# One-hots of the three merges in four operations, weights in groups of node rows, and GpSimd normalising in the third merge

### What is the reference?

```python
def gat_layer(h, W, a_src, a_dst, src, dst, concat):
    hp = (h @ W.T).reshape(n, nh, nf)
    e = leaky_relu((hp[src] * a_src).sum(-1) + (hp[dst] * a_dst).sum(-1), 0.2)
    ex = jnp.exp(e - segment_max(e, dst)[dst])
    alpha = ex / (segment_sum(ex, dst)[dst] + 1e-16)
    return segment_sum(hp[src] * alpha[..., None], dst)
def dot_attention(h, ...):                      # third graph layer
    q, k, v = split(h @ W_qkv + b_qkv)
    score = einsum('ehd,ehd->eh', q[dst], k[src]) * SCALE
    attn = softmax of score over the edges of each dst
    h_new = segment_sum(attn[:, :, None] * v[src], dst)
    h_out = jnp.transpose(h_new, (0, 2, 1)).reshape(n, DIM)
    return (h_out + h) @ W_out + b_out
x = x + gat_layer(relu(gat_layer(_layernorm(x), ...)), ...)
x = x + moe0(_layernorm(x))
x = x + dot_attention(_layernorm(x), ...)
x = x + moe1(_layernorm(x))
```

### What does the change do?

The last batch gathers 4 tiles instead of 10, since only those hold edges (`LAST`). In the third layer's batches the five additions of the batch before are moved (`DONE`): none between the score reductions, one ahead of the first scan, three after the second, one after the differences. In the merges all one-hots are kept (25 windows, 2 halves) and made in four operations, two before the heads' maxima and two after the heads are weighted. 25 windows are summed and evicted instead of 26. The weights are worked out in three groups of windows (0 to 10, 10 to 20, 20 to 25). In the third merge GpSimd makes the normalised input, stored in the order of heads, and adds it to the attention's sum; `Wout` is loaded in the matching order of rows by eight transfers; the products get four PSUM buffers instead of two, and the parts two pairs of buffers.

```diff
+LAST = (NT2 + NW - 1) * S - (NB - 1) * G
-            DONE = (2, 3, 3, 4, 4) if dots else (0, 1, 2, 3, 4)
+            DONE = (0, 1, 1, 4, 5) if dots else (0, 1, 2, 3, 4)
-                    over(pool, 0, NB, K, gather)
+                    over(pool, 0, NB - 1, K, gather)
+                    gather(NB - 1, (NB - 1) % K, (NB - 1) // K, LAST)
-                        dve.wait_ge(s_rows[k], r * (16 * G) + 16 * G)
+                        dve.wait_ge(s_rows[k], r * (16 * G) + 16 * count)
...
-                            if j >= 2:
-                                pe.wait_ge(s_eo, j - 1)
+                            if j >= 4:
+                                pe.wait_ge(s_eo, j - 3)
                             for c in range(KC):
-                                last = mm(p_o[j % 2][0:W, 0:D], to[j % 2][:, c, 0:W], wo[:, c, :],
+                                last = mm(p_o[j % 4][0:W, 0:D], to[j % 2][:, c, 0:W], wo[:, c, :],
...
-                            sp.dma_start(wo[:], t["Wout"].rearrange("(c p) o -> p c o", p=128)).then_inc(s_old, 16)
+                            by_head = t["Wout"].rearrange("(d h) o -> h d o", h=H)
+                            for h in range(H):
+                                at = h * (D // H)
+                                sp.dma_start(wo[at % 128:at % 128 + D // H, at // 128, :], by_head[h]).then_inc(s_old, 16)
...
                 def _(pool):
                     if l == 2:
-                        pool.wait_ge(s_old, 32)
+                        for j in range(NW):
+                            g.tensor_scalar(z[:, j, :].rearrange("p (h d) -> p d h", h=H),
+                                            xcur[:, j, :].rearrange("p (d h) -> p d h", h=H),
+                                            mean[:, j:j + 1], rstd[:, j:j + 1], ALU.subtract, ALU.mult).then_inc(s_ln, 1)
+                        pool.wait_ge(s_old, 16 * (1 + H))
                         for c in range(0, NW, 5):
                             pool.wait_ge(s_ln, c + 5)
                             g.tensor_tensor(xcur[:, c:c + 5, :], xcur[:, c:c + 5, :],
                                             bo[:].unsqueeze(1).to_broadcast([W, 5, D]), ALU.add).then_inc(s_bias, 5)
+                        for c in range(0, NW, 5):
+                            pool.wait_ge(s_part, c + 5)
+                            g.tensor_tensor(z[:, c:c + 5, :], z[:, c:c + 5, :], (part, more)[c // 5 % 2][0][:], ALU.add
+                                            ).then_inc(s_row, 5)
...
-                    with pe.Fori(0, NV // 2) as i:
-                        for k in range(2):
-                            pe.wait_ge(s_oh, i * 2 + k + 1)
-                            pe.wait_ge(s_ev, i * 2 + k + 1)
-                            for c in range(PC):
-                                last = mm(p_w[k][:, 0:RW], oh[:, k, c, :], hrows[:, c, :],
+                    for w in range(NW):
+                        if w in (0, 10):
+                            pe.wait_ge(s_oh, 1 + (w > 0))
+                        pe.wait_ge(s_ev, w + 1)
+                        for c in range(PC):
+                            last = mm(p_w[w % 2][0:W, 0:RW], oh[:, w, c, :], hrows[:, c, :],
...
-                    if l == 2:
-                        attention_input(0, 12)
                     act.wait_ge(s_hx, 1)
                     a.activation(hr[:], hx[:], ACT.Exp, scale=scale).then_inc(s_hr, 1)
...
+                    evict(0, 14)
+                    exponentials(0)
+                    evict(14, NW)
+                    exponentials(1)
+                    exponentials(2)
...
+                    def one_hots(lo, hi):
+                        for c in range(PC):
+                            last = v.tensor_tensor(oh[:, lo:hi, c, :],
+                                                   iota_row[0:PQ, 0:W].unsqueeze(1).to_broadcast([PQ, hi - lo, W]),
+                                                   hw[:, c, lo:hi].unsqueeze(2).to_broadcast([PQ, hi - lo, W]),
+                                                   ALU.is_equal)
+                        last.then_inc(s_oh, 1)
+                    dve.wait_ge(s_iota, 1)
+                    for c in range(PC):
+                        v.tensor_scalar(hw[:, c, :], winof[:], hdst[:, c:c + 1], -1.0, ALU.subtract, ALU.mult)
+                    v.drain()
+                    one_hots(0, 10)
                     dve.wait_ge(s_r, 1)
...
-                    with dve.Fori(0, NV // 2) as i:
-                        for k in range(2):
-                            dve.wait_ge(s_p, i * 2 + k + 1)
-                            for c in range(PC):
-                                last = v.tensor_scalar(oh[:, k, c, :], iota_row[0:PQ, 0:W],
-                                                       winof[:, bass.ds(i * 2 + k, 1)], hdst[:, c:c + 1],
-                                                       ALU.add, ALU.is_equal)
-                            last.then_inc(s_oh, 1)
-                    dve.wait_ge(s_ev, NV + 2)
+                    one_hots(10, NW)
+                    def sums_open(k):
+                        at = slice(*GROUPS[k])
+                        dve.wait_ge(s_ev, at.stop + 2)
...
+                    def sums_close(k):
+                        at = slice(*GROUPS[k])
...
+                        dve.wait_ge(s_ex, k + 1)
...
+                    sums_open(0)
+                    sums_close(0)
                     if l == 0:
                         for c in range(0, NW, 5):
+                            if c == 10:
+                                sums_open(1)
+                                sums_open(2)
+                                sums_close(1)
+                                sums_close(2)
...
                         mixed(0, 10)
+                        sums_open(1)
+                        sums_open(2)
                         moments_open(stats, lt, 0, s_var)
+                        sums_close(1)
+                        sums_close(2)
                         mixed(10, 14)
...
                         def scaled(c):
-                            if c:
-                                dve.wait_ge(s_row, c)
+                            if c >= 10:
+                                dve.wait_ge(s_row, c - 5)
+                            mine = (part, more)[c // 5 % 2]
                             for k, ac in enumerate((acc1, ac2)):
-                                v.tensor_tensor(part[k][:].rearrange("p w (d h) -> p w h d", h=H),
+                                v.tensor_tensor(mine[k][:].rearrange("p w (h d) -> p w h d", h=H),
                                                 ac[:, c:c + 5, 0:D].rearrange("p w (h d) -> p w h d", h=H),
                                                 sm[k][:, c:c + 5, :].unsqueeze(3).to_broadcast([W, 5, H, D // H]),
                                                 ALU.mult)
                             v.drain()
-                            vd(v.tensor_tensor(part[0][:], part[0][:], part[1][:], ALU.add))
-                            dve.wait_ge(s_ln, c + 5)
-                            v.tensor_tensor(z[:, c:c + 5, :], z[:, c:c + 5, :], part[0][:], ALU.add).then_inc(s_row, 5)
+                            v.tensor_tensor(mine[0][:], mine[0][:], mine[1][:], ALU.add).then_inc(s_part, 5)
...
                         scaled(0)
                         scaled(5)
+                        sums_open(1)
+                        sums_open(2)
+                        sums_close(1)
+                        sums_close(2)
```

More of the change, by code:

```diff
@@ L654, in _, with gather @@
                 def _(pool):
-                    def gather(n, k, r):
+                    def gather(n, k, r, count=G):
                         pool.wait_ge(s_ld[k], r * 32 + 32)
-                        for q in range(G):
+                        for q in range(count):
                             pool.wait_ge(s_z, n * G + (q + 1))
@@ L869, in multiply, with batch @@
                                         ALU.mult).then_inc(s_mul, 1)
-                    def batch(n, k, r, wins=None, ahead=True):
+                    def batch(n, k, r, wins=None, ahead=True, count=G):
                         def add_before(lo, hi):
@@ L941, in _ @@
                     for n in range(turns * K + 1, NB):
-                        batch(n, n % K, n // K, windows_of(mybir.EngineType.DVE, n - 1), ahead=n - 1 + K < NB)
+                        batch(n, n % K, n // K, windows_of(mybir.EngineType.DVE, n - 1), ahead=n - 1 + K < NB,
+                              count=G if n < NB - 1 else LAST)
                     wins = windows_of(mybir.EngineType.DVE, NB - 1)
@@ L957, in merge @@
                 hx = sb(name + "hx", [PQ, PC, H], F32, ph)
-                winof = sb(name + "winof", [PQ, NV], F32, ph)
-                oh = sb(name + "oh", [PQ, 2, PC, W], F32, ph)
+                winof = sb(name + "winof", [PQ, NW], F32, ph)
+                oh = sb(name + "oh", [PQ, NW, PC, W], F32, ph)
+                hw = sb(name + "hw", [PQ, PC, NW], F32, ph)
```

(82 more changed lines are left out.)

### Where does the old version spend its time?

How to read it: one execution, slowest core, us unless ns; L and a number is a source line. 1 busy time by engine, 2 the same in 40 slices (tenths; PEclk the granted TensorE clock), 3 DMA queues, 4 the chain that set the end, 5 groups by cost and what they waited for, 6 DMA issues and landing times. The chain is left out here.

```text
span 3406.5 us, 55058 instructions
## 1 busy us (share of the span) xinstructions
PE 2623.3 (77%) x12376; PEld 2114.4 (62%) x12377; DVE 2016.8 (59%) x4614; ACT 1291.2 (38%) x2957; POOL 1687.9 (50%) x1714
## 2 busy tenths in 40 slices
PE   4688887865888878766995748888887656699993
PEld 3466665654666666555995436666666545699993
DVE  4577676755677767565224748888888773411112
ACT  3233343323333333231331245566556424133331
POOL 0677777713777777401552047777777410122220
PEclk9677777787667777766997878888888776699997
DMA  5566666614665666315777267777877301555555
GB/s 97 151 155 157 158 160 159 152 38 121 154 161 152 156 157 158 87 33 198 214 212 178 67 192 227 225 231 224 235 217 230 108 0 39 214 183 177 182 186 149
DMA packets 211590, 535.97 MB, mean 157 GB/s; under 512 B 61860, under 2 KB 102159, under 8 KB 203337
## 3 DMA queue, kind: packets, MB, share of 16 engines
q0 software_dynamic: 96192, 284.94, 32.3%
q1 hardware_dynamic: 112649, 248.51, 23.7%
q10 hardware_dynamic: 2688, 1.82, 0.2%
HBM read 495.45 MB, written 39.68 MB: 157 GB/s over the span
## 5 line engine op out<-in xcount | busy, mean ns | idle before, releaser
L660 POOL DMA_INDIRECT e_rowbuf<-row_tab,e_idx x1440 | 1430.6, 993 | 787.9 <-DMA e_gates<-gate_tab 333.0
L130 PE MATMUL e_p_z<-e_rowbuf,e_hot 125*126 125x264 f32 (+2 forms) x2880 | 923.2, 477 | 21.4 <-DVE e_rowbuf L926 16.1
L130 PEld LDWEIGHTS e_p_z<-e_rowbuf,e_hot 125*126 125x126 f32 x2880 | 643.6, 234 | 173.8 <-issue 38.5
L130 PE MATMUL e_p_q<-z,e_codet 125*125 x960 | 319.2, 496 | 78.1 <-issue 58.5
L732 ACT ACTIVATE e_zb<-e_p_z 30x264 f32<-30x264 f32 (+1 forms) x480 | 174.8, 378 | 521.8 <-PE e_p_z L130 518.9
L1743 ACT ACTIVATE x_ht<-x_p_h,x_pack 128x128 f32<-128x128 f32 x704 | 200.7, 368 | 437.5 <-PE x_p_h L130 437.5
L130 PEld LDWEIGHTS x_p_h<-x_xt,x_pack 128*128 128x128 f32 x2816 | 337.0, 194 | 6.0
L130 PE MATMUL x_p_h<-x_xt,x_pack 128*128 128x128 f32 x2816 | 337.4, 277 | 0.0
L130 PE MATMUL x_p_y<-x_w,x_ht 128*128 x1408 | 323.4, 379 | 0.0
L130 PEld LDWEIGHTS e_p_q<-z,e_codet 125*125 125x125 f32 x960 | 229.4, 249 | 139.4 <-issue 91.4
L1664 POOL DMA_INDIRECT y_tab<-x_yb,x_home x120 | 119.2, 993 | 394.4 <-DVE x_yb L1771 391.1
(11 more groups left out here) (328 smaller groups left out, 3045.4 us busy)
## 6 DMA issues: line engine op xcount, KB each, us to landing
e_codet<-code_tab SPq DMA_DIRECT2D x144, 610.4 KB
x_pack<-in_pack SPq DMA_DIRECT2D x56, 1030.0 KB, 5.1
x_pack<-in_pack SPq DMA_DIRECT2D x64, 516.0 KB, 3.7
e_rowbuf<-row_tab,e_idx POOLq DMA_INDIRECT x1440, 5.5
x_got<-y_tab SPq DMA_DIRECT2D x20, 560.0 KB
x_w<-in_w SPq DMA_DIRECT2D x16, 512.0 KB, 9.3
x_w<-in_w SPq DMA_DIRECT2D x8, 1024.0 KB, 12.7
row_tab<-kv SPq DMA_DIRECT2D x5, 1120.0 KB
```

The source lines that it names most:

```text
L130: return nc.tensor.matmul(*args, **kw)
L660: g.indirect_dma_start(out=rowbuf[k][:, q, 0:ATT[l]["ROW"]], out_offset=None, in_=row_tab[l], in_offset=bass.IndirectOffsetOnAxis(ap=idx[k ...
```

### How fast was the old version?

| | |
|---|---|
| median of 3 runs | 3404.3 us (3398.11 to 3406.95) |
| profiled execution | 3408.47 us, span 3406.5 us |
| PE busy | 77% of the span |
| PE weight load | 62% |
| DVE busy | 59% |
| POOL busy | 50% |
| ACT busy | 38% |
| mean granted TensorE clock | 0.791 |

### What was predicted before the run?

The prediction took the stages as following one another, each gain counting in full, with GpSimd's gathers pacing the first two layers. Terms 8 + 10 + 6 + 6 + 28 = 58 us gave 3346 us, 8 in 10 between 3318 and 3376.

### What happened to the run time?

Faster: a run takes 1.6% less time than it did.

| | before | after |
|---|---|---|
| median time | 3405.6 us (4 runs, 3398.11 to 3409.64) | 3352.3 us (4 runs, 3341.95 to 3358.09) |
| ratio, 95% interval | | 0.9843 [0.9812, 0.9873] |
| profiled execution | 3408.47 us | 3358.09 us, span 3355.4 us |
| busy: PE, PE weight load, DVE, POOL, ACT | 77, 62, 59, 50, 38% | 77, 63, 59, 51, 38% |
| mean granted TensorE clock | 0.791 | 0.799 |

The account below looks back on a forecast made before the run.

Parts of the forecast that it names:

- Six gathers fewer in the last batch: First two layers' last batch: VectorE's waits of 3.33 and 4.80 us for gathered rows end, about 8 us.
- Moved additions in the third layer: Third layer's batches: scores come nearly 1 us a batch sooner until GpSimd limits; 5 to 20 us, taken as 10.
- GpSimd's limit of 13.8 us a batch: Third layer's batches: GpSimd becomes the limit at 13.8 us, against an average batch of 13.9 to 14.0.
- First and second merge: First two merges: ready one-hots bring windows closer and early weights overlap later windows; 6 us each.
- Weights in groups: Merges: first ten windows' weights worked out under the other fifteen; later groups cost some 6 us of small operations.
- Third merge: Third merge: first rows 22 us sooner with GpSimd normalising, plus 6 us from faster multiplications and four PSUM buffers: 28.
- The 6 us behind the start: Third merge's output product: multiplications fall from 2475 ns to 1.5 us, with four PSUM buffers; 6 us.
- The strongest way to the other side: Third merge: GpSimd needs over 4 us a window, product starts 54 us later, kernel ends near 3428; slower 0.03.

### Why the prediction held, and where its largest step failed

The time, 3352.3 us, lies 6 us above the 3346 that was predicted and inside the range of 3318 to 3376. The terms did not all hold. By the profiled executions the third merge gave 14 us less than its term, and the other terms, which were put too low, gave 7 us more between them. That the total came out so near is in part luck.

**Main cause.** The kernel went from 3405.6 to 3352.3 us because six stages that follow one another each became shorter, the three merges most: they gave 5.8, 8.9 and 14.0 us between the profiled executions. In the first two merges the sums of the windows run closer together, with all one-hots ready (25.1 us instead of 28.4 and 27.8), and groups of weights help the second. In the third 12.7 of the 14.0 us came behind the start of the output product, and VectorE's ten multiplications became 9.9 us shorter in all; the sums of its windows ended 33.9 us into the stage instead of 49.8, but the product waited for GpSimd and began only 1.2 us sooner. With the shorter last batch alone the kernel took 3395.1 us (10.4 less than before), with the moved additions in the third layer alone 3388.9 us (16.6 less, 11 to 22 by the interval). If the parts add up, some 26 us are left for the merges; no run had the merges' changes alone.

**Six gathers fewer in the last batch: 8 us, right.** VectorE began the last batch of the first two layers after waits of 3.33 and 4.80 us for gathered rows. Both are gone, and alone the change measured 10.4 us. In the third layer, where nothing was waited for there, the stage stayed at 732.9 us (732.6 before).

**Moved additions in the third layer: 10 us, mechanism right, size near.** The batches became 11.3 us shorter with all of the change and 13.1 with the moved additions alone; with the additions moved that stage took 715.6 to 724.5 us in six kernels, without 732.6 and 732.9. VectorE's wait for the turned maxima fell from 63.6 to 23.7 us; longer waits in front of the additions took most of that back. The prediction set GpSimd's limit of 13.8 us a batch against an average of 13.9 to 14.0. That average was too low: by the starts of the gathers a batch took 14.4 us before and 14.1 after. GpSimd is near its limit after the change, with 395.8 us of work for 374 gathers in a stretch of 540 us and 92.7 us between them in which nothing that the profile shows was waited for. That the gathers set what is left is read from the trace; no run changed them.

**First and second merge: 6 us each, right in size, only partly for the reason given.** They gave 5.8 and 8.9 us. Weights in groups were half of the argument. With all weights worked out at once the first merge was 1.2 us longer, no more than scatter, and the second 4.5 us. In the first merge most of the gain lies in the windows' matmuls, which took 25.1 us instead of 28.4: about 1 us of it is the 26th window (an estimate, a 26th of 28.4), and the rest is that the windows run closer together, with all one-hots kept and ready. Most of what the groups could bring there was lost on ScalarE: TensorE's wait before the product fell only from 9.7 to 8.0 us (9.6 with the weights worked out at once), because ScalarE's exponentials of later groups stand ahead of the copy that TensorE needs (timeline, kernel after, first merge):

```profile
744.10 1.49 DVE L1369 TENSOR_TENSOR z<-m_part 125x1280 f32<-125x1280 f32 x1
...
755.44 0.24 ACT L1211 ACTIVATE m_sm<-m_sm 125x40 f32<-125x40 f32 x1 [6.59 <-DVEq L1335]
...
757.00 0.36 ACT L288 ACTIVATE r_tr<-m_p_tr 128x250 f32<-128x250 f32 x1
...
757.50 0.65 PE L270 MATMUL m_p_tr<-ident,z 125*128 125x125 f32 x2 [8.01 <-ACT r_tr L288]
```

The first rows are ready at 745.6, and the copy of transposed rows comes at 757.00, right behind the last exponentials; TensorE was idle for 8.01 us.

**Third merge: 28 us, the step that failed.** The prediction said that the product would start 22 us sooner, because GpSimd would normalise 25 windows in 15 to 25 us by the rate of its bias addition (2989 ns for 1280 elements, 0.6 us for 256), and 6 us would come from faster multiplications and four buffers. The product started 64.05 us into the stage, against 65.29 before: 1.2 us sooner. Normalising took 46.8 us, and with 14.2 us of bias additions and a sum of 2.9 behind it that is the whole of the 64. VectorE's first part had been ready since 31.7 us. The mis-sized term is the rate, and it has two parts:

- One normalisation takes 1456 ns alone. In stored order it takes 1216 ns, so the strided order is 0.24 us of it; the rest is the operation, twice what was taken. Fourteen of them in a row without long work on VectorE took 19.01 us in the kernel with all weights worked out at once, so 25 would take about 34 us (an estimate).
- The other 13 us fall where VectorE runs long operations with two inputs in memory: the one-hots of 2.83 and 4.13 us and the parts between 2701 and 2710. The longest normalisation took 5.8 us, over the second one-hots. Where the parts came later, in the kernel with all weights worked out at once, the 25 took 39.6 us, 7.2 less, though nothing in them was changed. The Trainium skill, page "SBUF — State Buffer", section "Who interferes with whom", says that a VectorE instruction with two inputs in SBUF contends with a GpSimd instruction that reads SBUF. The long operations agree with this, and so does the other direction: under bias additions of 2.87 us VectorE's two-input operations took 2.7 to 2.9 us instead of 0.24. Two rows limit it. An operation of VectorE with one input and a constant took 2.72 us under an addition instead of 0.20, though the reciprocal with its one input kept 0.65. And under normalisations, which ran back to back from 2674.08, VectorE's short two-input operations mostly kept their time; there the measurement decides (timeline, kernel after, third merge):

```profile
2695.51 0.24 DVE L1332 TENSOR_TENSOR m_sm<-m_sm 125x80 f32<-125x80 f32 x1
```

That the normalising held the start was tested. With twelve windows back on ScalarE the product started 48.0 us into the stage and the kernel took 3343.8 us, 8.5 less than after. The stage became 9.7 us shorter, less than the 16 us of the earlier start, since TensorE, once started, waited 8.5 us for a copy that ScalarE ran behind exponentials of later groups. The start itself was no longer held by GpSimd: its bias additions fell on VectorE's weights, and it stood idle for 4.9 us until the first part came. With those additions left out as well the product started 36.1 us into the stage, the kernel took 3332.5 us, and the stage 146.9 instead of 170.0. That last kernel leaves out work that the result needs, so it bounds what a better order could give and does not show that it can be had.

**The 6 us behind the start were 12.7.** From the start of the product to the end of the stage the profiles show 118.7 us before and 106.0 after. The ten multiplications fell from 2475 to 1486 ns, which is 9.9 us in all, as predicted one by one. But four of the ten now stand ahead of the start, where two stood before, and the sum with the input left VectorE for GpSimd. How the 12.7 us divide between these and the four buffers was not run apart.

**The strongest way to the other side** was that GpSimd would need over 4 us a window. It needed 1.9 us on average: the direction of that doubt was right, and the size too small to turn the result.

### What carries over to other kernels?

Don't take the time of one kind of GpSimd instruction from another kind's time per element: here short normalisations cost twice as much an element as long additions, and long operations of GpSimd and VectorE lengthened those of the other engine, in both directions. Before moving work to an idle engine, lay its chain of work out in order of time: here the engine had to end 47 us of new work and 14 us of old before the one sum that everybody waited for, and with 12 of the 25 normalisations left on ScalarE the stage was 9.7 us shorter. When work is split into groups, look at what the later groups' small operations stand ahead of in each engine's program; twice the copy that TensorE waited for stood behind exponentials that nobody needed yet.

### What did the runs show of the hardware?

- A normalisation on GpSimd (one tile input, two factors a partition, 125x256, 4 bytes) took 1.22 us in stored order, 4.75 ns an element, and an addition of two tiles of 125x1280 2.87 us, 2.24 ns an element. The Trainium skill, page "GPSIMD Engine Reference", section 4.1, has two-input operations at about half of VectorE's rate, and the rows agree (2.87 us against VectorE's 1.49 for an addition of the same size). It has one-input operations at roughly line-rate, and there the rows differ and decide: 1.22 us for 256 elements, while VectorE's additions of 256 elements, one input in PSUM, took 0.42 us. Whether a cost for each instruction explains it was not tried.
- Written 32 elements (128 bytes) apart, the same operation took 1.46 us, a fifth more. On VectorE a multiplication of 1280 elements took 2.48 us with a strided output and 1.49 us without.
- Under GpSimd's additions, VectorE's two-input operations of 0.24 us lasted until an addition ended (2.7 to 2.9 us), and so did one with a single input and a constant (2.72 us instead of 0.20); a reciprocal kept its 0.65 us. In the other direction, a normalisation of 1.4 us stretched to 5.8 us over VectorE's long operations. Under normalisations VectorE's short two-input operations mostly kept their 0.24 us. What makes the difference was not tried.
